# Second-norm work of three token blocks placed in the last batch of attention

### Which function is being tuned?

```python
x = x + _L0_attn_ref(_layernorm(x), wq, wk, wv, wo)      # rotary, causal softmax, @ wo
x = x + _L0_ffn_ref(_layernorm(x), gate_q, gate_s, up_q, up_s, down_q, down_s)
#       _L0_ffn_ref: silu(x @ Wg.T) * (x @ Wu.T) @ Wd.T, W = q * s by groups of 128
x = x + _L1_attn_ref(_layernorm(x), ...)                 # power series over a gate, and a second FFN
x = x + _L1_ffn_ref(_layernorm(x), ...)                  # top-2 of 8 low-rank experts
```

### What was edited?

Both phases now share one block of instructions and one map of buffers (`at(name, shape, KB offset)`). `TokenPhase` is set up first; its engine programs call attention's. In the last batch attention's step lists call `beside` behind each step, and the token phase hangs its norm work there: the statistics, norms, transposes and splits of blocks 0, 1 and 2 (the last four tiles' splits around the final output projection), and the conversion of code tile 0. The first code and weight transfers are issued once the last `turn` of attention's first half in the last batch has been made. The norm of block 3 moves from units 10 to 13 to units 5 to 8. The units' down product waits once, at unit 3, for attention's last use of bank 7.

```diff
+        WH = at("aWH", [P, 4, KT, D], 0, F32R)
+        WL = at("aWL", [P, 4, KT, D], 32, F32R)
+        KTT = at("aKTT", [P, 2, HH // 2, 2, S], 64, F32R)
...
-        def run(eng, order, do):
+        def run(eng, order, do, beside):
 
             follow(do, -1, [s for s in order if ahead(s)])
             follow(do, 0, [s for s in order if s[0] not in ("at", "o")])
             with eng.Fori(1, B - 1) as i:
                 follow(do, i, order)
-            follow(do, B - 1, [s for s in order if not ahead(s)])
-            follow(do, B, [s for s in order if s[0] in ("at", "o")])
-
-        block = ctx.enter_context(nc.Block())
-
-        @block.sync
-        def _(sp):
+            for step in order:
+                if ahead(step):
+                    beside(".".join(str(v) for v in step))
+                else:
+                    do(B - 1, *step)
+                    beside(".".join(str(v) for v in step))
+            beside("end")
+            for step in order:
+                if step[0] in ("at", "o"):
+                    do(B, *step)
+                    beside("end." + ".".join(str(v) for v in step))
+
+        att = Attention()
+
...
+            fr_wait_full(sp, B - 1, ("turn", 0, 1, 1, 1))
...
-NORM_AT = {first + t: (L, t) for L, first in ((1, 0), (2, 5), (3, 10), (4, 46), (5, 51)) for t in range(4)}
-STATS_AT = {(2, 0): 2, (2, 1): 3, (3, 0): 7, (3, 1): 8, (4, 0): 44, (4, 1): 45, (5, 0): 49, (5, 1): 50,
+NORM_AT = {first + t: (L, t) for L, first in ((3, 5), (4, 46), (5, 51)) for t in range(4)}
+STATS_AT = {(3, 0): 2, (3, 1): 3, (4, 0): 44, (4, 1): 45, (5, 0): 49, (5, 1): 50,
             (6, 0): 54, (6, 1): 55}
...
-        self.RA = sb("eRA", [P, KT, E8 * R16 + E8])
+        self.RA = at("eRA", [P, KT, E8 * R16 + E8], 168)
...
-        power(0)
-        power(1)
+        attention.gpsimd(pool, beside)
+        for L in range(3):
+            power(L)
         for n in range(N0):
...
-            for L in (2, 3, 4, 5):
+            for L in (3, 4, 5):
...
-        act.wait_ge(self.s_cst, 48)
-        nc.scalar.activation(self.cdis[:, :], self.disc[:, :], ACT.Exp, scale=-1.0).then_inc(self.s_cd, 1)
-        codes(0)
-        for t in range(4):
-            norm(0, t)
-        for t in range(4):
-            high(0, t, t)
+        def beside(step):
+            if step in ("xt.0", "xt.1"):
+                t = 2 * int(step[-1])
+                norm(0, t)
+                norm(0, t + 1)
+            highs = ("score.15", "pv.4", "score.21", "score.23", "end", "end.at.0")
+            norms = ("pv.3", "flip.18", "pv.5", "score.23")
+            if step in highs:
+                n = 2 * highs.index(step)
+                high(n // 4, n % 4, 5)
+                high(n // 4, n % 4 + 1, 6)
+            if step in norms:
+                n = 2 * norms.index(step)
+                norm(n // 4 + 1, n % 4)
+                norm(n // 4 + 1, n % 4 + 1)
+            if step == "end.at.0":
+                codes(0)
+            if step == "end.at.1":
+                act.wait_ge(self.s_cst, 48)
+                nc.scalar.activation(self.cdis[:, :], self.disc[:, :], ACT.Exp, scale=-1.0).then_inc(self.s_cd, 1)
+
+        attention.scalar(act, beside)
         for n in range(N0):
             leave(n, 0)
             if n in NORM_AT:
                 norm(*NORM_AT[n])
             for i in range(F0 // P):
...
-                if FIRST0[i] - 1 == n:
+                if FIRST0[i] - 1 == n and i > 0:
...
-        for L in range(2):
-            stats(L, range(4))
-            moments(L)
-        for t in range(4):
-            low(0, t, t)
+        def beside(step):
+            pairs = ("stats", "norm", "xt.0", "xt.1", "rope.1.0", "rope.1.1")
+            if step in pairs:
+                n = pairs.index(step)
+                stats(n // 2, (n % 2 * 2, n % 2 * 2 + 1))
+                if n % 2:
+                    moments(n // 2)
+            lows = ("flip.14", "out.4", "out.5", "flip.23", "end", "end.at.0")
+            if step in lows:
+                n = 2 * lows.index(step)
+                low(n // 4, n % 4, 5)
+                low(n // 4, n % 4 + 1, 6)
+
+        attention.vector(dve, beside)
         dve.wait_ge(self.s_cst, 48)
...
-        for t in range(4):
-            turn(0, t, t)
+        def beside(step):
+            turns = ("proj.1.0.0", "proj.1.1.1", "turn.1.0.1.1", "turn.1.1.1.1", "end", "end.at.0")
+            if step in turns:
+                for n in (2 * turns.index(step), 2 * turns.index(step) + 1):
+                    if n >= 2:
+                        pe.wait_ge(self.s_xlo, n - 1)
+                    turn(n // 4, n % 4, 5 + n % 2)
+
+        attention.tensor(pe, beside)
...
+                if n == 3 and g == 0:
+                    pe.wait_ge(self.s_xlo, 12)
+                    attention.tail_free(pe)
...
-        attention_phase(nc, X, PB, ident, d["x"], d["wqkvo"], d["rope"], d["mask"], d["ident"])
-        token_phase(nc, X, PB, ident, d, out)
+        phase = TokenPhase(nc, ctx, X, PB, ident, d, out)
+        attention = attention_phase(nc, ctx, phase, X, PB, ident, d["x"], d["wqkvo"], d["rope"], d["mask"], d["ident"])
...
+        @block.tensor
+        def _(pe):
+            phase.tensor(pe, attention)
```

More of the change, by code:

```diff
@@ L85, in alloc, with attention_phase, sb @@
     return sb, sem
-def attention_phase(nc, X, PB, ident, x_in, wqkvo, rope_in, mask_in, ident_in):
+class Attention:
+    pass
+def attention_phase(nc, ctx, phase, X, PB, ident, x_in, wqkvo, rope_in, mask_in, ident_in):
     HH = H // 2
     NJ = 3 * UNITS
[L97 to L115, removed]
+    put, sem = alloc(nc, ctx)
+    at = phase.at
+    def sb(name, shape, dt=F32):
+        return put(f"a{name}", shape, dt)
+    if True:
+        WH = at("aWH", [P, 4, KT, D], 0, F32R)
+        WL = at("aWL", [P, 4, KT, D], 32, F32R)
+        KTT = at("aKTT", [P, 2, HH // 2, 2, S], 64, F32R)
+        QT = at("aQT", [P, 2, HH // 2, S], 96, F32R)
+        AO = at("aAO", [P, TPB, D], 112)
+        XTH = at("aXTH", [P, KT, S], 116, F32R)
+        XTL = at("aXTL", [P, KT, S], 120, F32R)
+        STK = at("aSTK", [P, TPB, HH, 4, HD], 124, F32R)
+        XN = at("aXN", [P, TPB, D], 132)
+        RA = at("aRA", [P, TPB, HH, HD], 136)
+        RB = at("aRB", [P, TPB, HH, HD], 138)
+        V = at("aV", [P, 2, TPB, HH, 32], 140)
+        PR = at("aPR", [P, 3, D], 148)
+        OT = at("aOT", [P, 2, S], 154)
+        PT = at("aPT", [P, 2, 4, 384], 156)
+        maskf = at("amaskf", [P, P], 156)
+        ATH = at("aATH", [P, KT, P], 168, F32R)
+        ATL = at("aATL", [P, KT, P], 170, F32R)
         rope = sb("rope", [P, 4, TPB, HD])
-        maskf = sb("maskf", [P, P])
         maskb = sb("maskb", [P, P], BF16)
@@ L231, in run, with sync @@
                 follow(do, i, order)
-            follow(do, B - 1, [s for s in order if not ahead(s)])
-            follow(do, B, [s for s in order if s[0] in ("at", "o")])
-        block = ctx.enter_context(nc.Block())
-        @block.sync
-        def _(sp):
+            for step in order:
[10 more added lines that the diff above has]
+        att = Attention()
+        def sync(sp):
             sp.dma_start(X[:, 0:TPB, :], x_in[0]).then_inc(s_x, 16)
@@ L251, in _, with gpsimd @@
                 wait_alone(sp, s_x, i * 16 + 16, s_sptick)
-        @block.gpsimd
-        def _(pool):
+            fr_wait_full(sp, B - 1, ("turn", 0, 1, 1, 1))
+        def gpsimd(pool, beside):
             nc.gpsimd.memset(half[:, :], -0.5).then_inc(s_half, 1)
@@ L271, in do, with scalar @@
                         nc.gpsimd.memset(V[:, :, :, :, HD:32], 1.0).then_inc(s_zero, 1)
-            run(pool, GPSIMD_STEPS, do)
-        @block.scalar
-        def _(act):
+            run(pool, GPSIMD_STEPS, do, beside)
+        def scalar(act, beside):
             act.wait_ge(s_cst, 48)
@@ L345, in do, with vector @@
                     nc.scalar.copy(ATH[:, :, :], OU[:, :].rearrange("p (k n) -> p k n", k=KT)).then_inc(s_ath, 1)
-            run(act, SCALAR_STEPS, do)
-        @block.vector
-        def _(dve):
+            run(act, SCALAR_STEPS, do, beside)
+        def vector(dve, beside):
             def do(b, kind, *a):
@@ L459, in split_weight, with tensor @@
                                         ALU.subtract).then_inc(s_wlo, 1)
-            run(dve, VECTOR_STEPS, do)
-        @block.tensor
-        def _(pe):
+            run(dve, VECTOR_STEPS, do, beside)
+        def tensor(pe, beside):
             for s in fr_free + sc_free + tp_free + [ou_free]:
@@ L587, in do, with tail_free @@
                         ins.then_inc(tl_full, 1)
-            run(pe, TENSOR_STEPS, do)
+            run(pe, TENSOR_STEPS, do, beside)
+        def tail_free(pe):
+            pe.wait_ge(tl_free, 4 * B)
+        att.sync, att.gpsimd, att.scalar, att.vector, att.tensor = sync, gpsimd, scalar, vector, tensor
+        att.tail_free = tail_free
+        return att
 GROUPS0 = ((0, 1, 2, 3, 4), (5, 6, 7, 8), (9, 10, 11, 12, 13))
@@ L644, in __init__ @@
```

(44 more changed lines are left out.)

### What did one profiled run look like?

How to read it: one execution, slowest core, us unless ns; L and a number is a source line. 1 busy time by engine, 2 the same in 40 slices (tenths; PEclk the granted TensorE clock), 3 DMA queues, 4 the chain that set the end, 5 groups by cost and what they waited for, 6 DMA issues and landing times.

```text
span 1433.8 us, 22302 instructions
## 1 busy us (share of the span) xinstructions
PE 1341.1 (94%) x8176; PEld 1110.6 (77%) x8176; DVE 905.6 (63%) x1641; ACT 746.3 (52%) x1512; POOL 358.1 (25%) x262
## 2 busy tenths in 40 slices
PE   4999999999999966899999999999999999999996
PEld 3788888888888744678778778777888888888885
DVE  6888888888888745776676677776532223223435
ACT  4776676776867727566655656643221121123333
POOL 4010100101000003566666666631011030120000
PEclk9999999999999988999999999999999999999998
DMA  3200000000000002300120130010010020000001
GB/s 143 98 1 1 1 0 0 0 0 0 0 0 0 1 20 85 103 1 1 45 74 0 45 104 9 9 52 23 0 45 22 1 65 2 9 15 0 30 30 59
DMA packets 15495, 39.24 MB, mean 27 GB/s; under 512 B 2240, under 2 KB 2624, under 8 KB 14912
## 3 DMA queue, kind: packets, MB, share of 16 engines
q1 hardware_dynamic: 15424, 38.30, 8.1%
HBM read 34.10 MB, written 4.19 MB: 27 GB/s over the span
## 4 chain that ended last, share of the span: by engine, by line
PE 49%; DVE 6%; ACT 2%; DMA 2%; issue 2%; POOL 1%; SPq 0%; DVEq 0%; ACTq 0%; POOLq 0%
PE PB L63 12%; PE PB L65 12%; PE PB L64 12%; PE PB L1387 6%; PE PB L1389 5%; DMA tRGI<-in_gu 1%; DVE tT L1050 1%; PE PB L1267 1%; DVE X L1067 1%; PE PB L1356 1%; ACT tT L878 1%; DVE tst L1024 1%; ACT tXN L846 1%; DVE tHL L1092 0%; DVE tDL L1077 0%
## 5 line engine op out<-in xcount | busy, mean ns | idle before, releaser
L1050 DVE SCALAR_TENSOR_TENSOR tT<-PB,tsgu,tT 128x512 f32<-128x512 f32 x224 | 157.7, 745 | 114.2 <-PE PB L1389 89.1
L793 POOL TENSOR_TENSOR tT<-tT 128x512 f32<-128x512 f32 x112 | 168.2, 1502 | 150.0 <-DVE tT L1050 150.0
L1387 PE MATMUL PB<-tXTH,tQ 128*128 128x512 f32 x448 | 178.9, 399 | 26.1 <-DVE tT L1050 19.2
L878 ACT ACTIVATE tT<-PB,tsgu 128x512 f32<-128x512 f32 x224 | 142.0, 686 | 112.6 <-PE PB L1389 102.1
L330 ACT ACTIVATE PR<-PB,nmx 128x128 f32<-128x128 f32 (+1 forms) x512 | 173.9, 429 | 35.3 <-DVE nmx L421 32.9
L1389 PE MATMUL PB<-tXTL,tQ 128*128 128x512 f32 x448 | 176.5, 394 | 0.0
L268 POOL TENSOR_TENSOR RA<-RA,RB 128x512 f32<-128x512 f32 x32 | 45.0, 1405 | 391.2 <-DVE RB L396 391.2
L1231 DVE TENSOR_TENSOR tHF<-PB,tSG 128x512 f32<-128x512 f32 x40 | 27.7, 692 | 180.8 <-PE PB L65 180.8
L421 DVE TENSOR_REDUCE nmx<-PB 128x2 f32<-128x512 f32 (+1 forms) x192 | 128.4, 684 | 17.1 <-PE PB L524 9.1
L1387 PEld LDWEIGHTS PB<-tXTH,tQ 128*128 128x128 f32 x448 | 84.9, 189 | 54.5 <-DVE tT L1050 26.8
L63 PE MATMUL PB<-tXTH,tGUH 128*128 128x512 f32 x320 | 125.2, 391 | 0.0
(11 more groups left out here) (171 smaller groups left out, 3136.6 us busy)
## 6 DMA issues: line engine op xcount, KB each, us to landing
tRGI<-in_gu SPq DMA_DIRECT2D x14, 512.0 KB, 4.8
tRG<-in_gu SPq DMA_DIRECT2D x10, 512.0 KB, 3.5
X<-in_x SPq DMA_DIRECT2D x8, 512.0 KB, 3.4
out<-X SPq DMA_DIRECT2D x8, 512.0 KB, 2.8
tRDI<-in_d SPq DMA_DIRECT2D x14, 256.0 KB, 2.7
tSC<-in_sd SPq DMA_DIRECT2D x14, 256.0 KB, 4.3
X<-in_wqkvo SPq DMA_DIRECT2D x3, 1024.0 KB, 7.3
tRD<-in_d SPq DMA_DIRECT2D x10, 256.0 KB, 3.2
```

Source lines behind the costliest of these rows:

```text
L793: nc.gpsimd.tensor_tensor(t[:, 0, :], t[:, 0, :], t[:, 1, :], ALU.add).then_inc(self.s_sum, 1)
L878: nc.scalar.activation(self.T[:, m % 4, p, :], PB[k][:, :], ACT.Identity, scale=self.sgu[:, c:c + 1]).then_inc(self.s_ta, 1)
L1050: nc.vector.scalar_tensor_tensor(t, PB[k][:, :], self.sgu[:, c:c + 1], t, ALU.mult, ALU.add).then_inc(self.s_tv, 1)
L1387: nc.tensor.matmul(PB[k][:, :], self.Q[i % 6][:, g, k, :], self.XTH[:, b, k, :], start=True, stop=False)
```

### What were the times without the change?

| | |
|---|---|
| median of 3 runs | 1438.09 us (1434.58 to 1438.46) |
| profiled execution | 1435.56 us, its span 1433.8 us |
| TensorE (PE) busy | 1341.1 us, 94% |
| VectorE (DVE) busy | 905.6 us, 63% |
| ScalarE (ACT) busy | 746.3 us, 52% |
| GpSimd (POOL) busy | 358.1 us, 25% |
| mean granted TensorE clock | 0.984 |

### What was predicted before the run?

At the boundary a chain of single steps was the limit, not any stage's throughput; from unit 14 on TensorE bounds the kernel. The sum was 1438.1 - 14.2 - 9 + 6 = 1420.9, predicted as 1421 us, range 1413 to 1429.

### Did it help?

| | before | after |
|---|---|---|
| median | 1436.34 us (1431.79 to 1438.46, 4 runs) | 1414.14 us (1413.83 to 1415.65, 4 runs) |
| profiled execution, its span | 1435.56, 1433.8 us | 1414.42, 1412.6 us |
| mean granted clock | 0.984 | 0.990 |

A forecast was written before the change was run, and what follows sets the result against it.

The forecast's parts named there:

- The gap: Between the last output projection's matmul and the first code matmul: doing the norm chain earlier removes 14.2 us.
- The early units: First units, thin between 556 and 596 us: eight more tiles' norms leave them, taking back 9 us, transposes included.
- a wait for codes stays: Early units: part of TensorE's idle time is waiting for code transfers, which stays, as their double buffer does; no separate size.
- The last batch: Attention's last batch, mostly its second half: added VectorE and ScalarE work partly delays the softmax chain, estimated at 6 us.
- the splits placed there: Around the last output projection: the splits fit into waits there, as does the codes' conversion; no time added in the sum.

### Why was the prediction right?

The main cause of the 22 us is that the changed kernel no longer stands through a norm at the boundary and no longer carries two blocks' norms in its first units. The gap between the last output matmul and the first code matmul fell from 14.61 to 0.23 us, and the 56 units from 401.2 to 391.8 us. Against these 23.8 us stand 6.4 us by which attention's last batch ended later; the output projection became 3.7 us shorter. The sum, 21.2 us with 0.1 at the end, is the whole difference of the two profiled spans.

Point by point:

- **The gap, forecast 14.2 us, measured 14.4.** The forecast read the serial chain of statistics, norm, transposes and split between the two matmuls and took it away whole. With block 0's norm alone in the last batch and the early codes, the gap is 0.22 us and the kernel takes 1425.30 us. With one program and the early transfers but no norm work moved, it stays at 11.66 us and the kernel takes 1432.56 us.
- **The early units, forecast 9 us, measured 9.4.** The cause was right: with the norms of blocks 1 and 2 put back into the units (and block 3's back to its old place) and all else early, the units took 401.25 us again; with only block 2 put back, 395.16, and the kernel 1420.65 us. So the norms are the cause, and not codes that arrive early. The forecast was also right that a wait for codes stays: in the changed kernel ScalarE still waits 3.63 us for a code transfer, until 551.85 us. The size was right in part by luck. It was taken from 10.7 us of idle TensorE time between 556 and 596 us, with the transposes counted in. Up to the seventh unit only 4.1 us of idle time went (14.2 to 10.1). The other half of the gain came between 611 and 668 us, where TensorE was idle 2.4 of 56.5 us: 1.9 us of idle time went there, and 2.7 us of TensorE's own work, the 16 transposes of a block.
- **The last batch, forecast +6 us, measured +6.4.** The 6 us were an estimate of how much of the added work would delay the chain, and the size came out. The work does not cost evenly, though. Block 0's tiles with block 1's statistics already made the batch 5.6 us longer (1425.30 us in all); the norms, copies and splits of eight more tiles added 0.9. About 1 of the 5.6 us is a stretch at TensorE's lower clock that only the smaller kernel had, so the eight tiles cost nearer 2 us by this estimate. Another 2.7 or so are block 1's statistics between two copies of probabilities. With the statistics moved earlier, into a window where VectorE was 77% busy, the kernel took 1413.40 us, no different (ratio 0.9849 against 0.9852): TensorE was busy 8.17 of 10 us in that window instead of 10.00, and the first copy of the batch came 2.8 us later.
- **The missing term, 3.7 us.** The sum held the output projection's time fixed. Before, 18 of its 24 matmuls ran at the lower clock, 0.43 us apart instead of 0.23, which is 18 x 0.2 = 3.6 us; the granted clock in that stretch was 0.68. In the changed kernel it is 1.00 and none is slow; the steps between the matmuls took the same time in both, as the forecast had said of the splits placed there. TensorE had been idle in a third of the stretch ahead of the drop (5.12 busy of 8 us between 508 and 516 us); the changed kernel's transposes fill part of such waits, those of block 2 around the projection itself. Without block 2's part 7 matmuls were slow, without blocks 1 and 2 12. With idle transposes (of the identity, read by nobody) at fourteen places in the kernel with block 0 alone, none was, and the projection was 2.4 us shorter than without them; with such transposes at four places 8 were still slow. By the Trainium skill, page "TensorE: Matmul & The Clock Gate", section "Part 1: The HAM clock gate", the throttled state is the default and activity releases it; these runs agree as far as activity goes, as the drop went away with work in the waits.

The step that failed is thus an omission: the sum priced what was removed, moved and added, and left a stretch in between at its old duration, though its granted clock of 0.68 could have been read from the profile before. With the term the sum would have been 1417, nearer to the measured 1414. Of the 3 us that are left, 1.8 are the starting point: the forecast began at 1438.1 us, the median of three runs, and with a fourth it was 1436.3. What part of the changed kernel's full clock is due to which transposes stays open: the dips lie in whole stretches that shift between kernels, and only one execution of each was profiled.

### What carries over to other kernels?

Where two stages meet, look for a chain that runs over several engines with each mostly idle, and start it inside the stage before: here a chain of 14 us vanished, and 9 us from the units behind it, for 6 us of delay. Do not price the delay by idle shares: an engine that is 77% busy can still have no room, because another one waits for each of its steps; here some 3 us of statistics on VectorE came at nearly their full time in either of two places (2.7 and 2.8 us). And read the granted clock of every stretch that the change borders on, for work that fills TensorE's waits can also make the matmuls behind them faster; work added only to fill them gave back no more than it cost here (with idle transposes at fourteen places the last batch was 3.4 us longer than without any, the projection 2.4 and the units 0.9 us shorter, and the kernel took 1426.17 us against 1425.30).

### What did the runs show of the hardware?

- Matmuls of 512 columns start 0.23 us apart at a granted clock of 1.00 and 0.43 us apart at the lower level. The Trainium skill, page "TensorE: Matmul & The Clock Gate", section "Wait — 56ns, not 53.3ns?", states 426.7 ns for 512 columns at the lower level and 215.7 ns at the upper; the first agrees with the trace, the second is lower than the 0.23 us measured here.
- A dip to the lower level can move instead of going away. With block 0 alone in the last batch the clock was 0.50 between 514.5 and 517 us and between 524.5 and 531 us; with idle transposes at four places it was 0.50 between 501.5 and 504.5 us and between 532.2 and 535.2 us, and the mean granted clock of the run was 0.988 against 0.987 without them.
